# A vision tower's tokens, attention and quantised feed-forward in one program: first three tiles embedded in float32, deeper x and output buffers, one factor moved to GpSimd, new orders

## The chip, the cores and the metric

The kernel runs on all 8 cores of one Trainium2 chip. Each core takes 16 of the 128 images and never talks to the others, so all eight run the same program on different data. The time is that of the slowest core, in microseconds of the device. The page and the trace below show core 1, the slowest of the profiled execution. Engine names are those of the profile: PE is TensorE, DVE VectorE, ACT ScalarE, POOL GpSimd, and SP is the queue that issues the transfers.

## The reference, cut to what matters

Each image of 3x224x224 gives 196 patches of 768 numbers. The reference computes, in float32:

```
h = patches @ W.T + b                                  # 768 -> 256, per patch
h = h + attention(layernorm(h))                        # local half: causal over 196, 8 heads of 16
                                                       # global half: 4 patches compressed to 1, causal over 49
                                                       # both projected, gated by a softmax over 2, concatenated
h = h + ffn(layernorm(h))                              # 256 -> 1024 (silu(gate) * up) -> 256
# in ffn each matmul takes an activation quantised per row
#   scale = 127 / clip(max|x|, 1e-5);  xq = clip(round(x * scale)) / scale
# and a weight quantised to -1, 0, 1 by the mean of its absolute values
```

## The kernel before, in words

A core has 3136 patch rows, cut into 25 tiles of 128 rows (the last has 64). Every engine's work is written out by hand as one long list of calls, and each call waits on semaphores for its inputs and for the buffers it overwrites. Five such lists stand beside each other (SP, PE, ACT, DVE, POOL). An engine never leaves its own order, so a call that waits holds back all that follows it on its list.

**Embedding.** The product of x (768 deep, six blocks of 128) and W is made from split operands. ACT rounds x to a short float32 form (`x_high`, line 1852), DVE (tiles 0 to 6) or POOL (tiles 7 on) subtracts to get the rest (`x_low`, lines 2465 and 3331), and the same is done once for W (`w_high`, 1844, and `w_low`). PE then makes 18 products of 256 columns for each tile: `embed_high` 12 of them (lines 580 and 583) and `embed_low` six (line 591). x comes through three buffers of 384 KB (`XT = 3`), and `load_x(t)` on SP (line 336) waits until the rest of tile t-3 has been made. Until the first `exp` writes there, W lies in the buffer `pt0`, which the rows call `pt`.

**First layer norm.** DVE adds the bias (`keep_h`) and takes statistics (`stats1`, `moments1`). POOL makes the factors (`factors1`): for tiles 0 to 6 it negates the mean, adds epsilon, raises to -1/2 and multiplies (lines 3261, 3251, 3253, 3266), and ACT normalises with scale and bias. From tile 7 on it only adds epsilon and raises, and POOL normalises with mean and factor (line 3275). PE turns the result (line 601), ACT copies it.

**Attention.** Two images make a pair. PE projects q and k (line 611) and v (622), and compresses four patches to one (633). Those products have plain float32 operands. The q and k are cut into three bf16 parts by ACT, DVE and POOL, and many small transfers (`spread_part`, `spread_global`) lay them out for the score products. 20 slots (16 images, 4 global groups) run through scores, maximum (DVE 2593), shifts (split by POOL, placed by a transfer), turned scores, `exp` (ACT 1940), cutting of the future (POOL 3315), weighing (PE 747, 753) and output projection (782).

**Feed-forward.** Batches of three tiles are gated, normalised and quantised. For each tile PE makes four products of 512 columns for each half (line 803), ACT the silu (2006), DVE the product with it (2465), then `scale_product`: the largest absolute value (2724), a clip and a reciprocal (2468, 2729) and the factor `pinv` that scales the result back (2468, the row with `w_floor`). ACT quantises (2016), a transfer turns the tile, DVE casts it (2737), PE multiplies with the last weight (811), ACT scales by `pinv` (`scale_down`, 2025) into one of two output buffers, POOL adds h (`add_residual`, 3350), SP stores. `exp` and silu need different tables of ACT, so each change between them in ACT's list costs an ACT_TABLE_LOAD.

Of the kernel before, what the change touches and what calls it, by code (L numbers as in the profile page):

```python
# [9 lines left out]
ALU = mybir.AluOpType  # L10
# [71 lines left out]
XT = 3  # L82
XB = 2
ON_ACT = 7
ON_DVE = 7
# [51 lines left out]
SEMAPHORES = """bias_tok_in qkv_in comp_in proj_in raw0_in raw1_in raw2_in tok0_in tok1_in stk0 stk1 stkg shift0 shift1 out0 out1  # L137
# [12 lines left out]
def build(nc, a, out):  # L150
    ctx = ExitStack()
    with ctx:  # L152
# [26 lines left out]
        w_floor = sb("w_floor", [P, 1], F32)  # L179
# [84 lines left out]
        res = sb("res", [P, 2, E], F32)  # L264
# [18 lines left out]
        ffw = (a["ffn_gate"], a["ffn_up"], a["ffn_down"])  # L283

# [18 lines left out]
        def _(sp):  # L303
            def load_tok(j):

                k = slice(j * KP // 2, (j + 1) * KP // 2)
                sp.dma_start(w_tok[:, k, :], a["w_tok"][:, k, :]).then_inc(S[f"tok{j}_in"], 16)

# [81 lines left out]
            def store(t):  # L390
# [3 lines left out]
                sp.dma_start(o_dram[t * P:t * P + n, :], res[0:n, t % 2, :]).then_inc(S[f"out{t % 2}"], 16)  # L394

            load_x(1)
            load_x(0)
            load_tok(0)
            load_tok(1)
            load_x(2)  # L400
            load_bias_tok()
            load_x(4)
            load_x(3)
            load_weight(0)
            load_x(5)
            load_x(6)
            load_x(7)
            load_proj()
            load_x(8)
            load_qkv()  # L410
            load_x(9)
            load_weight(1)
            load_x(10)
            load_comp()
            key_ones()
            load_x(11)
            load_weight(2)
            spread_part(1, True)
            spread_part(0, False)
            load_x(12)  # L420
# [3 lines left out]
            spread_global(0, 1, True)  # L424
            spread_global(0, 0, False)
            spread_global(0, 1, False)
            load_x(13)
            spread_part(3, True)
            spread_part(2, True)
            spread_part(2, False)  # L430
            place_shifts(0)
            spread_part(3, False)
            load_x(15)
            place_shifts(1)
            place_shifts(2)
            load_x(14)
            spread_part(4, False)
            spread_part(5, True)
            place_shifts(3)
            spread_part(5, False)  # L440
            spread_part(4, True)
            place_shifts(4)
            spread_global(1, 1, True)
            load_x(16)
            spread_global(1, 0, True)
            load_x(17)
            spread_global(1, 0, False)
            spread_global(1, 1, False)
            place_shifts(5)
            spread_part(6, True)  # L450
            spread_part(6, False)
            spread_part(7, True)
            spread_part(7, False)
            load_x(18)
            turn_prod(0)
            load_x(19)
            place_shifts(6)
            turn_prod(1)
            load_x(20)
            turn_prod(2)  # L460
            place_shifts(7)
            store(0)
            store(1)
            place_shifts(8)
            store(2)
            spread_part(8, True)
            turn_prod(3)
            load_x(21)
            spread_part(9, True)
            place_shifts(9)  # L470
            turn_prod(4)
            spread_part(9, False)
            turn_prod(5)
            spread_part(8, False)
            store(3)
            load_x(22)
            store(5)
            load_x(23)
            store(4)
            spread_global(2, 0, True)  # L480
            turn_prod(6)
            spread_part(10, True)
# [4 lines left out]
            load_x(24)  # L487
            spread_part(11, False)
            spread_part(10, False)
            turn_prod(8)  # L490
            place_shifts(10)
# [1971 lines left out]
        def _(dve):  # L2463
# [215 lines left out]
            def ln2_scales(b):  # L2679
# [9 lines left out]
                if b == 0:  # L2689
                    dve.wait_ge(S["scaled"], 10)  # L2690
# [920 lines left out]
```

## Time and profile before

| | us |
|---|---|
| runs | 343.37 and 358.27, median 350.82 |
| profiled execution | 341.94, of which the span of core 1 is 340.1 |
| spans of the eight cores | 335.4 to 340.1 |
| PE, DVE, ACT, POOL busy | 298.5, 274.3, 244.3, 225.9 |
| PE, DVE, ACT, POOL share of the span | 88%, 81%, 72%, 66% |
| read from HBM, written | 15.02 MB, 3.21 MB |

The profiled execution takes 1.84 us more than the span of its slowest core. Shares are averages over very different stages (a head in which little has arrived, a long middle, a tail with only feed-forward), so they have to be read stage by stage. A matmul's record includes the time until its result has drained, so neighbouring records overlap and a sum of durations is more than the time they take. The price of one is the distance from start to start.

### The profile page before, as it was taken

How to read it: one execution, taken by the hardware profiler on the slowest of the kernel's cores; microseconds unless marked ns; L12 is line 12 of the kernel's file. 1: busy time of each engine (PE TensorE's matmuls, PEld its weight loads, DVE VectorE, ACT ScalarE, POOL GpSimd, SP SyncE). 2: the span in 40 equal slices, each digit the busy share in tenths (PEclk: the TensorE clock that was granted, in tenths of full speed). 3: DMA queues.
4: the chain of work that ended last, by engine and by line, in shares of the span. 5: the costliest groups of instructions: out<-in, count | busy, mean ns of one | idle time of the engine just before them, and what ended most of it. 6: DMA issues, size and time to landing. Idle time of an engine off the chain costs nothing. (4 is left out here: it accounts for less than half of the span.)

```text
span 340.1 us, 9086 instructions; the slowest of 8 cores (335.4 to 340.1 us)
## 1 busy us (share of the span) xinstructions
PE 298.5 (88%) x3088; PEld 231.1 (68%) x3088; DVE 274.3 (81%) x735; ACT 244.3 (72%) x504; POOL 225.9 (66%) x389
## 2 busy tenths in 40 slices
PE   0896989999999999999999999999899998665855
PEld 0895888787888677777867677787676775532423
DVE  1597269677787999998889998685999998899990
ACT  3251843237664978989978768876888999899961
POOL 6055689979988767869777864998747417473122
PEclk9999699999999999999999999999999999997987
DMA  7867996932343755035724697246334203312472
GB/s 192 255 186 189 299 193 141 157 89 74 105 108 93 133 122 127 26 71 117 164 81 85 120 119 122 51 83 63 76 83 92 68 4 63 83 28 63 86 147 54
DMA packets 57311, 37.52 MB, mean 110 GB/s; under 512 B 37058, under 2 KB 53426, under 8 KB 56882
## 3 DMA queue, kind: packets, MB, share of 16 engines
q1 hardware_dynamic: 57266, 36.95, 50.6%
q8 instruction: 25, 0.41, 0.5%
q14 instruction: 20, 0.16, 0.2%
HBM read 15.02 MB, written 3.21 MB: 54 GB/s over the span
## 5 line engine op out<-in xcount | busy, mean ns | idle before, releaser
L2593 DVE TENSOR_REDUCE nmax<-bank 68x2 f32<-68x392 f32 (+2 forms) x104 | 59.0, 591 | 8.2 <-PE bank L685 4.4
L803 PE MATMUL bank<-w_up,zt 128*128 128x512 bf16 (+1 forms) x200 | 51.1, 387 | 5.2 <-ACT zt L1995 4.1
L1940 ACT ACTIVATE pt<-bank 128x392 f32<-128x392 f32 (+2 forms) x112 | 47.2, 473 | 10.8 <-PE bank L718 7.4
L580 PE MATMUL bank<-w_hi,x_hi 128*128 128x256 f32 (+1 forms) x150 | 41.3, 308 | 9.4 <-ACT w_hi L1844 8.9
L583 PE MATMUL bank<-w_lo,x_hi 128*128 128x256 f32 (+1 forms) x150 | 39.5, 296 | 0.6 <-DVE w_lo L2465 0.6
L3350 POOL TENSOR_TENSOR res<-res,h 128x256 f32<-128x256 f32 (+1 forms) x25 | 18.4, 741 | 29.9 <-ACT res L2025 29.9
L2006 ACT ACTIVATE sg<-bank,au 128x512 f32<-128x512 f32 (+1 forms) x50 | 33.4, 687 | 6.3 <-PE bank L803 5.3
L580 PEld LDWEIGHTS bank<-w_hi,x_hi 128*128 128x128 f32 (+1 forms) x150 | 30.4, 202 | 10.1 <-ACT x_hi L1852 8.9
L1852 ACT CAST x_hi<-xt 128x768 fp32r<-128x768 f32 (+1 forms) x25 | 20.4, 819 | 22.5 <-DMA xt<-in_x 16.0
L3331 POOL TENSOR_TENSOR x_lo<-xt,x_hi 128x768 fp32r<-128x768 f32 (+1 forms) x18 | 31.9, 1775 | 5.6 <-ACT x_hi L1852 4.4
L2465 DVE TENSOR_TENSOR prod<-bank,sg 128x512 f32<-128x512 f32 (+1 forms) x50 | 33.0, 679 | 2.4 <-ACT sg L2006 2.2
L3315 POOL TENSOR_SCALAR_AFFINE_SELECT pt<-pt 128x1024 f32<-128x1024 f32 (+1 forms) x32 | 29.4, 934 | 7.9 <-ACT pt L1940 7.6
L803 PEld LDWEIGHTS bank<-w_up,zt 128*128 128x128 bf16 (+1 forms) x200 | 17.8, 99 | 23.4 <-issue 5.6
L811 PE MATMUL bank<-w_dn,ptt 128*128 128x256 bf16 (+1 forms) x200 | 28.3, 290 | 5.9 <-DVE ptt L2737 5.7
L2016 ACT ACTIVATE p<-prod,pq 128x1024 int16<-128x1024 f32 (+1 forms) x25 | 28.8, 1151 | 3.5 <-DVE pq L2729 3.4
L2724 DVE TENSOR_REDUCE pq<-prod 128x1 f32<-128x1024 f32 (+1 forms) x25 | 30.2, 1210 | 1.2 <-ACT res L2025 0.5
L583 PEld LDWEIGHTS bank<-w_lo,x_hi 128*128 128x128 f32 (+1 forms) x150 | 30.2, 202 | 1.0 <-DVE w_lo L2465 0.9
L811 PEld LDWEIGHTS bank<-w_dn,ptt 128*128 128x128 bf16 (+1 forms) x200 | 19.7, 104 | 12.6 <-issue 5.6
L3275 POOL TENSOR_SCALAR ln<-h,mv,rs 128x256 f32<-128x256 f32 (+1 forms) x18 | 24.7, 1372 | 0.8
L591 PE MATMUL bank<-w_hi,x_lo 128*128 128x256 f32 (+1 forms) x150 | 24.5, 300 | 0.6 <-POOL x_lo L3331 0.6
L3340 POOL TENSOR_TENSOR pr_room<-pr_room,gw 128x256 f32<-128x256 f32 (+1 forms) x25 | 15.6, 625 | 13.9 <-DVE gw L2465 13.9
L591 PEld LDWEIGHTS bank<-w_hi,x_lo 128*128 128x128 f32 (+1 forms) x150 | 20.5, 192 | 1.7 <-POOL x_lo L3331 0.7
(170 smaller groups left out, 827.6 us busy)
## 6 DMA issues: line engine op xcount, KB each, us to landing
xt<-in_x SPq DMA_DIRECT2D x24, 384.0 KB, 4.5
ks<-part SPq DMA_DIRECT2D x48, 98.0 KB, 3.8
qs<-part SPq DMA_DIRECT2D x48, 98.0 KB, 3.5
out<-res SPq DMA_DIRECT2D x24, 128.0 KB, 2.1
gqs<-gpart SPq DMA_DIRECT2D x24, 49.0 KB, 2.4
gks<-gpart SPq DMA_DIRECT2D x24, 49.0 KB, 2.5
prod<-in_ffn_gate SPq DMA_DIRECT2D x1, 1024.0 KB, 8.7
pr_room<-in_ffn_up SPq DMA_DIRECT2D x1, 1024.0 KB, 12.6
```

The costliest lines, as they stand in the source:

```text
L580: mm(o, x_hi[:, t % XB, k, 0:n], w_hi[:, k, :], start=(k == 0), stop=False)
L583: m = mm(o, x_hi[:, t % XB, k, 0:n], w_lo[:, k, :], start=False, stop=False)
L591: m = mm(bank[b][0:n, 0:E], x_lo[:, t % XB, k, 0:n], w_hi[:, k, :], start=False, stop=(k == KP - 1))
L803: m = mm(bank[b][0:n, :], zt[:, t % 2, k, 0:n], w_up[:, k, c:c + HALF], start=(k == 0), stop=(k == 1))
L811: m = mm(bank[b][0:n, 0:E], ptt[:, t % 2, k, 0:n], w_dn[:, k, :], start=(k == 0), stop=(k == NK - 1))
L1940: act.activation(dst, src, ACT.Exp, scale=HD ** -0.5).then_inc(S["exp_ready"], 1)
L2006: act.activation(sg[0:n, half, :], bank[b][0:n, :], ACT.Silu, scale=au[0:n, s, 0, i:i + 1]).then_inc(S["sg_ready"], 1)
L2465: return dve.tensor_tensor(o, x0, x1, op)
L2593: dve.tensor_reduce(o, i, AX_X, ALU.max, negate=True).then_inc(S["s_read"], 1)
L2724: dve.tensor_reduce(pq[0:n, b, 0:1], prod[0:n, t % 2, :], AX_X, ALU.max, apply_absolute_value=True).then_inc(S["pmax_ready"], 1)
L3315: pool.affine_select(out=m, in_=m, compare_op=ALU.is_ge, fill=0.0, base=0, pattern=[[0, m.shape[1]], [1, m.shape[2]]], channel_multiplier= ...
L3331: pool.tensor_tensor(x_lo[:, t % XB, :, 0:n], xt[:, t % XT, :, 0:n], x_hi[:, t % XB, :, 0:n].bitcast(F32), ALU.subtract).then_inc(S["x_lo_ ...
```

## The change

1. `DIRECT = 3`: tiles 0, 1 and 2 are no longer split. PE multiplies x and W as plain float32 operands, six products of 256 columns for each tile. `x_high` and `x_low` of these tiles are gone, and `w_high`, `w_low` still run for the tiles behind. W arrives in three transfers of 256 KB and the first x tile in three of 128 KB.
2. `XT = 4` buffers for x. `load_x(t)` waits for the rest of tile t-4, or for the finished product where that tile is a direct one. `RS = 3` output buffers.
3. `pinv` leaves `scale_product` on DVE, and POOL makes it in `scale_back` from the clipped maximum, which gives the same value. `w_floor` is gone.
4. `factors1` makes all four operations for every tile, and POOL's `normalise1` takes scale and bias.
5. All five lists are in a new order.

```diff
-XT = 3
+XT = 4
 XB = 2
+RS = 3
 ON_ACT = 7
+DIRECT = 3
...
             def load_tok(j):
-                k = slice(j * KP // 2, (j + 1) * KP // 2)
+                k = slice(2 * j, 2 * j + 2)
...
+            def load_first(j):
+                k = slice(2 * j, 2 * j + 2)
+                sp.dma_start(xt[:, 0, k, :], x[0, :, k, :]).then_inc(S[f"xk{j}_in"], 16)
...
             def load_x(t):
-                free(sp, S["x_lo_ready"], t - XT + 1)
+                if t - XT >= DIRECT:
+                    sp.wait_ge(S["x_lo_ready"], t - XT - DIRECT + 1)
+                elif t >= XT:
+                    sp.wait_ge(S["tok_ps"], t - XT + 1)
...
+            def embed_direct(t, b):
+                n = tile_rows(t)
+                if t:
+                    pe.wait_ge(S[f"x_in{t % XT}"], x_value(t))
+                for k in range(KP):
+                    if t == 0 and k % 2 == 0:
+                        pe.wait_ge(S[f"xk{k // 2}_in"], 16)
+                        pe.wait_ge(S[f"tok{k // 2}_in"], 16)
+                    m = mm(bank[b][0:n, 0:E], xt[:, t % XT, k, 0:n], w_tok[:, k, :], start=(k == 0), stop=(k == KP - 1))
+                m.then_inc(S["tok_ps"], 1)
...
-                ts(pq[0:n, b, 5:6], pq[0:n, b, 0:1], au[0:n, s, 3, i:i + 1], w_floor[0:n, :], ALU.mult, ALU.max).then_inc(S["pinv_ready"], 1)
...
-                if t < ON_ACT:
-                    pool.tensor_tensor(nm1[0:r, b], zero[0:r, 0, 0:1], mv1[0:r, b, 0], ALU.subtract).then_inc(S["nm1_ready"], 1)
-                rstd(rs1[0:r, b], mv1[0:r, b, 1], ve1[0:r, b], "ve1_ready", "rstd1", t)
...
+                layernorm_factors(mv1[0:r, b, 1], mv1[0:r, b, 0], ve1[0:r, b], nm1[0:r, b], rs1[0:r, b], nb1[0:r, b],
+                                  ("ve1_ready", "nm1_ready", "rstd1", "nb1_ready"), t)
...
+            def scale_back(t):
+                _, s, i = in_batch(t)
+                n, b = tile_rows(t), t % 4
+                pool.wait_ge(S["pclip_ready"], t + 1)
+                pool.tensor_tensor(pq[0:n, b, 5:6], pq[0:n, b, 1:2], au[0:n, s, 3, i:i + 1], ALU.mult).then_inc(S["pinv_ready"], 1)
```

The heads of three of the new lists, before and after:

```
SP before    x1 x0 W0 W1 x2 bias x4 x3 ffn_gate x5 x6 x7 proj(6) x8 qkv x9 ffn_up x10 comp key_ones(2) x11 ffn_down spread...
SP after     W1 W2 x0a W0 x0b x0c x1 bias x2 x3 x4 x5 qkv x6 x7 x8 x9 ffn_gate x10 ffn_up comp proj(6) x11 x12 x13 spread... ffn_down ...
PE before    tiles 0-3, high4 turn0 low4 high5 turn1 low5 tile6 total0 tile7 turn2 turn3 high8 qk0 qk1 turn4 setup high9 v0 ...
PE after     direct 0-2, tile3 tile4 high5 high6 low5 low6 turn0 high7 turn1 high8 high9 turn2 turn3 low7 qk0 qk1 v0 low8 ...
POOL before  consts f0 f1 f2 f3 x_low7 f4 x_low8 f5 f6 low_part0 x_low9 x_low10 low_part1 f7 x_low11 norm7 ...
POOL after   consts f0 f1 f2 x_low7 f3 f4 f5 x_low8 x_low9 low_part0 f6 x_low10 low_part1 x_low11 x_low12 ...
```

In ACT's list the changes between `exp` (with the gate's) and silu number 22 before and 22 after. Behind the last `exp` of a score there are five before (silu 17, gate 7, silu 18, gate 8, silu 19) and three after (silu 17, gates 7 and 8 together with silu 18 ahead of them, silu 19). PE weighs the last slot with 36 of 50 halves of the up product issued before, and 36 after.

## Rows read from the trace of the kernel before

**Rows 1.** Windows of 20 us; columns stand in the first line.

```profile
core 1: us, PE busy (x) PEld busy (x) DVE busy (x) ACT busy (x) POOL busy (x), PEclk, DMA share, GB/s
0.00:20.00 20.00, 10.44 (x63) 10.18 (x64) 8.82 (x18) 6.91 (x8) 6.78 (x30) 1.00 0.79 221
20.00:40.00 20.00, 16.22 (x110) 14.84 (x110) 12.17 (x33) 9.78 (x22) 11.55 (x27) 0.83 0.82 214
40.00:60.00 20.00, 18.49 (x138) 16.98 (x137) 15.99 (x29) 9.79 (x28) 17.76 (x18) 1.00 0.87 185
120.00:140.00 20.00, 19.51 (x275) 15.67 (x274) 19.15 (x55) 17.50 (x36) 14.03 (x26) 1.00 0.44 106
220.00:240.00 20.00, 19.54 (x243) 16.26 (x231) 13.55 (x42) 13.61 (x38) 17.69 (x30) 1.00 0.51 71
300.00:320.00 20.00, 13.77 (x74) 6.64 (x72) 18.89 (x57) 18.86 (x35) 8.95 (x18) 0.91 0.25 58
```

**Rows 2.** Timeline of ACT, head: start, duration, instruction, idle time before it.

```profile
6.50 1.56 ACT L1852 CAST x_hi<-xt 128x768 fp32r<-128x768 f32 x2 [4.43 <-DMA xt<-in_x]
9.51 0.83 ACT L1844 CAST w_hi<-pt 128x768 fp32r<-128x768 f32 x1 [0.72 <-DMA pt<-in_w_tok]
33.00 0.83 ACT L1852 CAST x_hi<-xt 128x768 fp32r<-128x768 f32 x1 [6.82 <-DMA xt<-in_x]
```

**Rows 3.** Timeline of PE, head.

```profile
8.94 0.55 PE L580 MATMUL bank<-w_hi,x_hi 128*128 128x256 f32 x1 [8.94 <-ACT w_hi L1844]
12.62 1.48 PE L591 MATMUL bank<-w_hi,x_lo 128*128 128x256 f32 x6
18.30 0.88 PE L591 MATMUL bank<-w_hi,x_lo 128*128 128x256 f32 x6
34.48 0.66 PE L601 MATMUL bank<-id_f,ln 128*128 128x128 f32 x2 [3.78 <-ACT ln L1830]
37.50 2.58 PE L611 MATMUL bank<-lnq,w_qkv 128*128 128x392 f32 x4
45.87 2.90 PE L633 MATMUL bank<-lnr,w_qkv 128*128 128x196 f32 x16
```

**Rows 4.** Windows of 2 us, head, columns as in Rows 1.

```profile
14.00:16.00 2.00, 2.00 (x12) 2.00 (x12) 1.69 (x3) 0.00 (x0) 0.00 (x0) 1.00 0.99 288
16.00:18.00 2.00, 2.00 (x19) 2.00 (x19) 1.55 (x4) 0.83 (x1) 0.00 (x0) 1.00 0.87 261
34.00:36.00 2.00, 1.52 (x7) 1.55 (x8) 0.00 (x0) 2.00 (x9) 2.00 (x3) 0.50 0.94 294
36.00:38.00 2.00, 2.00 (x9) 1.83 (x9) 0.00 (x0) 1.88 (x6) 1.58 (x6) 0.50 1.13 287
38.00:40.00 2.00, 2.00 (x5) 1.00 (x4) 0.20 (x1) 0.90 (x2) 0.19 (x1) 0.58 0.88 277
```

**Rows 5.** Timeline of POOL and, last row, of DVE in the head.

```profile
20.51 0.18 POOL L3261 TENSOR_TENSOR nm<-zero,mv 128x1 f32<-128x1 f32 x1
21.63 0.19 POOL L3266 TENSOR_TENSOR nb<-nm,rs 128x1 f32<-128x1 f32 x1
57.88 0.20 POOL L3251 TENSOR_TENSOR ve<-mv,eps 128x1 f32<-128x1 f32 x1
58.83 1.80 POOL L3275 TENSOR_SCALAR ln<-h,mv,rs 128x256 f32<-128x256 f32 x1
29.95 1.03 POOL L3266 TENSOR_TENSOR nb<-nm,rs 128x1 f32<-128x1 f32 x1
29.66 1.27 DVE L2468 TENSOR_SCALAR prod<-prod,w_scale 128x2048 f32<-128x2048 f32 x1
```

**Rows 6.** Timeline of DVE near the end.

```profile
326.33 0.26 DVE L2468 TENSOR_SCALAR pq<-pq,au,w_floor 128x1 f32<-128x1 f32 x1
326.50 0.42 DVE L2737 CAST ptt<-pti 128x1024 bf16<-128x1024 int16 x1
```

**Rows 7.** Groups of ACT: times, busy us, mean ns, idle before.

```profile
L2006 ACT ACT_TABLE_LOAD x11 | 14.1, 1283 | 0.2
```

More of the change, by code:

```diff
@@ L2022, in scale_down @@
                 act.wait_ge(S["pinv_ready"], t + 1)
-                free(act, S[f"out{t % 2}"], 16 * (t // 2))
+                free(act, S[f"out{t % RS}"], 16 * (t // RS))
                 n = tile_rows(t)
-                act.activation(res[0:n, t % 2, :], bank[b][0:n, 0:E], ACT.Copy, scale=pq[0:n, t % 4, 5:6]
+                act.activation(res[0:n, t % RS, :], bank[b][0:n, 0:E], ACT.Copy, scale=pq[0:n, t % 4, 5:6]
                                ).then_inc(S["dn_read"], 1)
-            x_high(0)
@@ new lines, in _ @@
+            keep_values(0, 1)
+            x_high(13)
+            high_part(2, 6)
+            high_part(3, 4)
+            x_high(14)
+            keep_global_values(0, 3)
+            keep_ln1t(7, 4)
+            keep_values(1, 2)
+            keep_ln1t(8, 5)
+            keep_ln1t(9, 4)
+            keep_ln1t(10, 7)
+            high_part(4, 5)
+            high_part(5, 6)
+            exp(0, 0, 2)
+            exp(0, 1, 5)
+            exp(0, 2, 7)
+            exp(0, 3, 1)
+            exp(0, 4, 2)
@@ L2165, in _ @@
-            keep_out(6, 7)
+            silu(2, 0, 3)
+            silu(2, 1, 7)
+            exp(5, 5, 1)
+            exp(6, 0, 5)
+            quantise(1)
+            exp(6, 1, 7)
+            exp(6, 2, 2)
+            normalise2(3)
+            exp(6, 3, 4)
+            keep_out(5, 1)
+            normalise2(4)
+            normalise2(5)
+            scale_down(0, 2)
+            quantise(2)
+            keep_ln1t(13, 5)
+            keep_out(6, 1)
+            x_high(18)
+            exp(7, 0, 2)
@@ L2192, in _ @@
+            x_high(19)
+            scale_down(2, 0)
+            keep_ln1t(14, 4)
+            silu(4, 1, 5)
+            quantise(3)
+            keep_out(7, 0)
+            keep_ln1t(15, 5)
+            keep_heads(6, 6)
+            keep_z(5, 4)
+            high_part(8, 2)
+            quantise(4)
+            silu(5, 0, 6)
+            high_part(9, 0)
+            keep_heads(7, 7)
+            exp(8, 0, 6)
+            exp(8, 1, 7)
+            exp(8, 2, 0)
             exp(8, 3, 6)
-            exp(8, 4, 4)
+            exp(8, 4, 7)
@@ L2402, in _ @@
-            keep_out(19, 4)
+            keep_heads(18, 0)
+            scale_down(13, 6)
+            keep_out(19, 1)
             normalise2(18)
@@ new lines, in _ @@
+            negated_max(10, 4, 0)
+            rest_global(2, 5)
+            product(7, 1, 1)
+            negated_max(10, 5, 6)
+            ln2_max(9)
+            ln2_max(10)
+            ln2_max(11)
+            keep_prod_t(6)
+            product(8, 0, 7)
+            ln2_scales(3)
+            up_scales(3)
+            product(8, 1, 1)
+            scale_product(7)
+            keep_h(19, 3)
+            rest_part(10, 6)
+            scale_product(8)
+            product(9, 0, 0)
+            product(9, 1, 3)
@@ L3418, in _ @@
             gated_add(5)
-            factors1(13)
+            scale_back(0)
+            scale_back(1)
             cut_future(4, 1)
@@ L3542, in _ @@
             add_residual(16)
+            scale_back(18)
+            scale_back(19)
+            scale_back(20)
             add_residual(17)
```

3226 lines of the change are left out of this document (1580 added, 1646 removed).

## The prediction, made before the changed kernel had run

> **What bounds the kernel now.** I read the windows first, because the shares of the whole span mix three stages [rows 1]. The reader should see that the engine close to 20 of 20 us changes. In the head (0 to 40 us) none is: PE is busy for 10.44 and 16.22 us, and the transfers take about 0.8 of their engines. From 40 to 300 us PE is the fullest in most windows (18.49, 19.51, 19.54), with POOL at 17.76 and 17.69 in two of those rows and DVE at 19.15 in the third. In the tail PE falls to 13.77 while DVE and ACT both stand at 18.9. So a saving on DVE counts in the tail, a saving on PE in the middle, and in the head what counts is when things arrive.
>
> Then I read the head event by event. PE's first product starts at 8.94 us, when ACT has rounded half of W [rows 3]. Later it sits idle for 3.78 us until 34.48, waiting for a normalised tile from ACT [rows 3]. ACT itself had waited 6.82 us for an x tile, until 33.00 [rows 2]. In SP's list that x8 stands behind the six small projection loads. PE's granted clock is at 0.50 (1.2 GHz) after this stall and back only during 38 to 40 us [rows 4].
>
> The sum is made against the profiled execution: 341.94 us, span 340.1. It lies 8.9 us under the median of the two runs shown (350.82), which are 14.9 us apart, and 1.4 us under the lower one. About 2%, or 7 us, is what a measurement of this kernel can tell from no change.
>
> **A, the start.** Before, 768 KB of x had arrived when ACT began at 6.50 us, and all 1536 KB of x1, x0 and W when it took the second half of W at 9.51 [rows 2]: 3.9 ns per KB. The new queue needs W1, W2, x0a and W0 for the first product, 896 KB, so it starts near 6.50 + 128 x 0.0039 = 7.0 us. ACT and DVE are out of that path.
>
> The new product costs more. The plain float32 products of the compression show 16 records of 196 columns in 2.90 us [rows 3]. The program writes one compression as eight products (four row offsets by two halves), so each is two records. Less 0.16 us of drain that makes 0.171 us per record, for 256 columns 0.224, and 0.447 us per product. At half clock the four records of 392 columns in 2.58 us [rows 3] give, less the same drain, 0.605, for 256 columns 0.395, and 0.79 per product; doubling the first gives 0.89. I take 0.85. A tile costs six of these: 2.7 us at full and 5.1 us at half clock. A split tile costs 18 short products. Six of them take 1.48 us at half and 0.88 at full clock [rows 3], with drain, so 0.12 each at full clock and 2.1 us for a tile.
>
> Before, tile 2 is finished at 18.30 + 0.88 = 19.2 us [rows 3]. The clock went up near 15.7 us: the window of 14 to 16 has 12 products, the next one 19, and that spacing shows it, not the clock's column, which has 1.00 in both [rows 4]. That is 6.8 us after the first product. New, 6.8 us after 7.0 would be 13.8, but PE no longer waits for the other operand behind its first product, so I take 12.8. By then 5.8 / 0.85 = 6.8 products are done, and the other 11.2 take 5.0 us. Tiles 0 to 2 end at 17.8, a gain of **1.3 us**. If the clock goes up at 11 us the gain is 2.3. If it stays down through all three tiles they end at 7.0 + 15.3 = 22.3, a loss of 3.1. The three `x_high` and three `x_low` are covered: ACT and DVE have more than half of the first 20 us free [rows 1].
>
> **B, the stall in the head.** x8 and x9 now stand ahead of all feed-forward and projection loads, and a fourth buffer lets x7 be requested when tile 3 is split instead of tile 4. If the stall goes whole, it returns 3.78 us of idle PE and the half clock behind it: half of the 1.52 + 2.0 us busy between 34 and 38 and 0.42 of the 2.0 up to 40 [rows 4], 2.6 us. That is 6.4 us at most. What is late next is the transfers. They fill 0.79, 0.82 and 0.87 of the first three windows [rows 1], some 50 us of work in 60. Nearly all of it but the 1 MB of ffn_down must precede the first scores, and SP now issues x11, x12 and x13 ahead of the first spreads. Each of those waits for the rest of the tile four before it, and the spreads for the scores wait behind. I take off 2 us for that: **4.4 us**, between 0 and 6.4.
>
> **C, the middle.** POOL gets more work. `factors1` with four operations takes from 20.51 to 21.63 + 0.19, 1.31 us; with two, from 57.88 to about 58.73, where the next starts after its wait at 58.83, so 0.85 to 0.95 [rows 5]. That is 0.4 us for each of 18 tiles, 7.2 us. `scale_back` is one operation on one column, 0.19 us like the last of the factors [rows 5], 25 times, 4.8 us. Together POOL gains 12 us on 225.9. Its windows at 17.7 of 20 [rows 1] receive 3 or 4 tiles' share there, so 18.5 to 19. A pull forward of the head by 5 us squeezes them further. I take a loss of **1.5 us**, between 0 and 5. A gain is excluded, as this only adds work to an ordered list. The relief of DVE is covered by PE in these windows. It would count only where DVE stands at 19.15 [rows 1], and I cost it at nothing. Bias and scale in place of mean and factor change no duration of `normalise1`.
>
> A single `scale_back` need not cost 0.19 us. The multiplication of 0.19 us took 1.03 at 29.95, ending at 30.98, while a DVE operation on two thousand elements ran from 29.66 to 30.93 [rows 5]. The Trainium skill, SBUF — State Buffer, section Who interferes with whom, says that such a DVE instruction holds a port that it shares with GpSimd, and the other one blocks for its whole length. This speaks against moving any step to GpSimd. By that rule a `scale_back` can wait out a DVE cast of 0.42 us; if all 25 did, the sum would be up to 10.5 us worse. Here the row agrees that a POOL operation can be held.
>
> New orders by themselves may give or take. The number of table loads is the same, and so is the work issued before the last slot, so I cost them at nothing with 3 us either way.
>
> **D, the tail.** Near the end DVE's `pinv` takes 0.17 us from its start to the next (326.33 to 326.50) [rows 6]. Nine tiles are scaled from 280 us on, 1.5 us. Two table loads fewer behind the last scores save ACT 2 x 1.28 us [rows 7], but DVE at 18.89 of 20 stands beside it [rows 1], so only 0.5 counts. The third output buffer I cost at nothing. A `scale_down` now needs POOL, which has 11 of 20 us free there [rows 1]. Sum **2.0 us**, between 0.5 and 4.
>
> **The sum.** 341.94 - 1.3 - 4.4 + 1.5 - 2.0 = 335.7, so **336 us** (336.0 to give the unknown orders their due).
>
> **The rivals.**
>
> *The stall only moves.* The transfers bind the head: scores wait for the spreads behind x11 to x13. For it speaks a DMA share of 0.87 in 40 to 60 us. Against it speak 1 MB moved behind the first spreads and 0.18 of the first 40 us left free. B gives nothing: 341.94 - 1.3 + 1.5 - 2.0 = 340.1 us.
>
> *Everything lands.* A 2.3, B 6.4, D 4, C costs nothing: 341.94 - 12.7 = 329.2 us. For it speaks that nothing else in the head's windows is full. Against it speaks POOL.
>
> *The clock stays down.* The direct tiles run whole at half clock: A is a loss of 3.1, the sum 340.1. The four float32 records at 37.50 ran while the clock came back [rows 3, 4], which speaks against it.
>
> *POOL becomes the bound, and the result is slower.* Place: 40 to 160 us and 220 to 240, where `x_low`, `normalise1` and the cuts feed PE. It decides from the point where POOL's demand per 20 us passes PE's 19.5. Then its whole added 12 us lies on the path and the head's gain is lost in the queue: 341.94 + 12 - 2.0 - 1.3 = 350.6 us. With half of it, 344.6. For it speak the two windows of 17.7 [rows 1]. Against it speak 8.45 idle us of POOL in 20 to 40, to which early steps can move, and 5.97 in 120 to 140 [rows 1].
>
> **How the numbers follow.** Chances: forecast (333 to 338.5) 0.42; everything lands 0.19; stall only moves or clock stays down 0.26; POOL bound 0.13, of which 0.09 is slower by over 2%. Over 2% faster means under 335.1. That takes everything lands and a little over half of the forecast, 0.42. Slower by over 2%, above 348.8, has 0.09. The rest is 0.49. For 8 in 10 the range takes in the middle between forecast and the best case at the bottom, 329.5, and half of POOL's price above, with the 1.4 us of the lower run over the profiled execution, 346.
>
> **What would show each step.** A: first product near 7 us, 36 records of 256 columns on the direct line, end of tile 2 near 17.8, and the clock at 1.00 by 13 us. B: no idle PE over 1.5 us before 50 us, no 0.50 windows there, and the compression's first product well ahead of 45.87. C: POOL at 18.5 or more in 40 to 120 us, its busy total near 238, PE's waits on POOL under 2 us. D: no `w_floor` row on DVE, DVE busy near 267, five table loads become three behind the last scores. The prediction is wrong if PE shows a new stall of several us before the first scores, if PE waits for `x_lo`, `ln` or cuts of POOL in the middle, or if ACT's `scale_down` waits for `scale_back`.

## The result, and the profile after

The changed kernel is slower. Its median is 354.23 us (11 runs) beside 350.62 us for the kernel before (10 runs), and the ratio is 1.031, with an interval of 1.026 to 1.035. The medians stand closer than that, because executions in which some cores ran at a lower clock, five of the ten of the kernel before, are left out of every ratio here. I had forecast 336 us. The profiled execution took 353.32 us (span 351.6); before it was 341.94.

The first reading is the page's line of busy time, for the changed kernel (core 5, its slowest):

```profile
PE 304.7 (87%) x3070; PEld 233.0 (66%) x3070; DVE 275.1 (78%) x706; ACT 244.1 (69%) x501; POOL 222.3 (63%) x450
```

Over the whole span no engine has become the bound. POOL's sum, which I expected near 238, fell from 225.9 to 222.3. In the head the stall is gone. The timeline of PE on core 5 (start, duration, instruction, idle before) answers to [rows 3]:

```profile
7.61 10.70 PE L598 MATMUL bank<-pt,xt 128*128 128x256 f32 x36 [7.61 <-DMA pt<-in_w_tok]
17.96 0.47 PE L609 MATMUL bank<-w_hi,x_hi 128*128 128x256 f32 x1
...
42.39 1.93 PE L662 MATMUL bank<-lnr,w_qkv 128*128 128x196 f32 x10 [0.76 <-ACT lnr L1895]
```

The three direct tiles are done by 18.3 us, and the compression starts at 42.39. The 45.87 of [rows 3] is of core 1, and the cores of one execution differ here by several us: core 1 went from 45.87 to 39.37, core 5 from 42.73 to 42.39, and the median of the eight from 43.0 to 40.7, 2.3 us earlier. PE's idle time at 34 us is gone. It was 3.78 us on core 1, but 1.0 to 3.8 over the cores, 2.1 in the median, and is 0.3 to 0.8 now. The loss comes behind that. Windows of 20 us on core 5, columns as in [rows 1]:

```profile
20.00:40.00 20.00, 18.77 (x148) 17.66 (x148) 11.38 (x29) 11.83 (x26) 12.95 (x29) 1.00 0.92 263
40.00:60.00 20.00, 17.69 (x132) 15.77 (x131) 19.12 (x38) 7.80 (x18) 16.64 (x14) 1.00 0.81 215
60.00:80.00 20.00, 16.80 (x224) 12.83 (x226) 15.86 (x40) 9.89 (x26) 18.13 (x48) 1.00 0.62 130
100.00:120.00 20.00, 16.81 (x181) 12.00 (x180) 16.38 (x45) 14.16 (x31) 13.11 (x25) 0.91 0.55 109
180.00:200.00 20.00, 18.17 (x134) 13.27 (x134) 19.49 (x46) 15.74 (x31) 12.40 (x21) 1.00 0.36 79
240.00:260.00 20.00, 18.65 (x216) 12.57 (x215) 17.31 (x43) 15.64 (x35) 11.99 (x25) 0.91 0.41 82
300.00:320.00 20.00, 12.61 (x66) 7.73 (x66) 16.66 (x54) 15.83 (x26) 9.33 (x20) 0.84 0.33 65
```

From 20 to 40 us PE is busy for 18.77 (18.83 in the mean of the cores, 17.32 before). Then it falls below the 18.5 to 19.5 of [rows 1]: 17.69, 16.80 and 16.81, and its clock drops twice between 100 and 260 us. DVE is nearly full in two of these windows (19.12 and 19.49), and POOL stands at 18.13 from 60 to 80 us. In the windows at 100 and 240 us PE starves with free engines around it.

### The profile page after: what moved, and what is told of

Read it like the earlier page. It is cut to its first block and busy times, and to the rows that moved or that the text cites. A ratio compares the mean times of both kernels' runs of the same rounds, so it can differ in the third digit from the quotient of the medians.

```text
span 351.6 us, 9103 instructions; the slowest of 8 cores (342.5 to 351.6 us)
## 1 busy us (share of the span) xinstructions
PE 304.7 (87%) x3070; PEld 233.0 (66%) x3070; DVE 275.1 (78%) x706; ACT 244.1 (69%) x501; POOL 222.3 (63%) x450
## 5 line engine op out<-in xcount | busy, mean ns | idle before, releaser
L832 PE MATMUL bank<-w_up,zt 128*128 128x512 bf16 (+1 forms) x200 | 55.8, 421 | 8.5 <-ACT zt L2016 4.7
L832 PEld LDWEIGHTS bank<-w_up,zt 128*128 128x128 bf16 (+1 forms) x200 | 19.9, 106 | 31.3 <-issue 14.1
L609 PE MATMUL bank<-w_hi,x_hi 128*128 128x256 f32 (+1 forms) x132 | 34.4, 297 | 1.0 <-ACT x_hi L1873 1.0
L840 PE MATMUL bank<-w_dn,ptt 128*128 128x256 bf16 (+1 forms) x200 | 28.2, 289 | 7.3 <-DVE ptt L2752 6.9
L1873 ACT CAST x_hi<-xt 128x768 fp32r<-128x768 f32 (+1 forms) x22 | 17.8, 815 | 20.8 <-DMA xt<-in_x 16.1
L612 PE MATMUL bank<-w_lo,x_hi 128*128 128x256 f32 (+1 forms) x132 | 32.3, 282 | 0.0
L2037 ACT ACTIVATE p<-prod,pq 128x1024 int16<-128x1024 f32 (+1 forms) x25 | 28.7, 1148 | 3.0 <-DVE pq L2745 3.0
L840 PEld LDWEIGHTS bank<-w_dn,ptt 128*128 128x128 bf16 (+1 forms) x200 | 19.5, 103 | 13.7 <-DVE prod L2483 5.3
L609 PEld LDWEIGHTS bank<-w_hi,x_hi 128*128 128x128 f32 (+1 forms) x132 | 24.7, 187 | 2.1 <-ACT x_hi L1873 1.0
L612 PEld LDWEIGHTS bank<-w_lo,x_hi 128*128 128x128 f32 (+1 forms) x132 | 24.8, 188 | 0.1
L3252 POOL TENSOR_TENSOR ve<-mv,eps 128x1 f32<-128x1 f32 (+2 forms) x34 | 6.9, 203 | 27.7 <-DVE mv L2572 22.0
L3255 POOL TENSOR_TENSOR rs<-ve,half_neg 128x1 f32<-128x1 f32 (+2 forms) x34 | 21.6, 635 | 0.0
L620 PE MATMUL bank<-w_hi,x_lo 128*128 128x256 f32 (+1 forms) x132 | 20.8, 295 | 0.0
```

The lines of the kernel that those rows point to most:

```text
L609: mm(o, x_hi[:, t % XB, k, 0:n], w_hi[:, k, :], start=(k == 0), stop=False)
L612: m = mm(o, x_hi[:, t % XB, k, 0:n], w_lo[:, k, :], start=False, stop=False)
L832: m = mm(bank[b][0:n, :], zt[:, t % 2, k, 0:n], w_up[:, k, c:c + HALF], start=(k == 0), stop=(k == 1))
L840: m = mm(bank[b][0:n, 0:E], ptt[:, t % 2, k, 0:n], w_dn[:, k, :], start=(k == 0), stop=(k == NK - 1))
L2037: act.activation(p16[0:n, t % 2, :], prod[0:n, t % 2, :], ACT.Copy, scale=pq[0:n, t % 4, 3:4]).then_inc(S["p16_ready"], 1)
```

## Experiments: is it a part, or the order?

**All parts in the old order.** The change has four parts and new lists for five engines. This kernel takes every part, but keeps the order of before.

```diff
 @block.gpsimd      (the list of before, and in it:)
+            scale_back(0)     # where tile 0's clip had ended before, and so for 25 tiles
 @block.tensor
-            embed_high(0, 0)
-            embed_low(0, 0)
+            embed_direct(0, 0)
```

> All parts of the change (direct tiles in thirds, four x and three output buffers, the back-scaling factor on GpSimd, the new factors and form of normalise1) but in the order of the kernel before on every engine; scale_back(t) stands on GpSimd where the clip of tile t ended before. Theory 'the new order gives the gain away': the parts keep their 4 to 6 us, ratio to the kernel before 0.975 to 0.99, some 342 to 347 us. Rival 'a part is guilty' (a wait on GpSimd's factor, or work put onto GpSimd): ratio 1.01 to 1.03, 354 to 361 us.

It took 338.12 us, ratio 0.982 (0.977 to 0.988). It beats both kernels. The parts save 6.2 us, and the new order then costs 1.031 / 0.982, which is 5.0% or 17 us (3.9 to 6.0% by the ends of the two intervals), with the same instructions: both pages count 3070, 706, 501 and 450 on PE, DVE, ACT and POOL. The page's line for this kernel (core 3), and windows of its core 5, to stand beside those above:

```profile
PE 299.7 (89%) x3070; PEld 231.6 (69%) x3070; DVE 267.8 (80%) x706; ACT 242.0 (72%) x501; POOL 222.3 (66%) x450
```

```profile
40.00:60.00 20.00, 18.95 (x145) 16.46 (x144) 15.80 (x35) 7.83 (x24) 18.81 (x27) 1.00 0.94 183
60.00:80.00 20.00, 20.00 (x314) 16.56 (x313) 16.72 (x40) 10.32 (x30) 16.73 (x39) 1.00 0.49 97
100.00:120.00 20.00, 19.43 (x176) 14.75 (x176) 17.47 (x51) 16.56 (x33) 16.64 (x33) 1.00 0.72 118
180.00:200.00 20.00, 19.68 (x176) 15.18 (x175) 19.69 (x49) 15.08 (x27) 13.83 (x30) 1.00 0.69 119
240.00:260.00 20.00, 19.87 (x291) 14.45 (x290) 19.27 (x53) 18.13 (x35) 11.49 (x29) 1.00 0.48 92
```

Window for window PE is fuller: 20.00 beside 16.80, 19.43 beside 16.81. DVE does the same 706 instructions in 267.8 us here and in 275.1 in the new order (269.1 and 274.6 in the mean of the cores).

To see where the time goes I summed, in windows of 10 us, PE's busy time multiplied by its granted clock, as a mean over the eight cores. This is PE's work done by a time, in us at full clock; the columns behind the first are differences from it.

```
by us   all parts, old order   before   changed   new head only
 40            29.8             -2.8     +1.6        +1.3
 60            48.8             -3.7     +0.3        -0.9
 90            78.6             -4.3     -4.8        -8.7
110            97.7             -4.2     -4.7        -9.9
120           107.3             -4.3     -7.2       -10.0
190           175.3             -4.5     -7.8       -10.3
200           185.2             -4.5     -9.1       -10.4
240           224.1             -4.4     -8.7        -9.5
250           234.0             -5.0    -10.6       -10.1
280           262.6             -4.4    -10.6        -9.6
```

The kernel before keeps its distance of 4.4 us, which is the head's gain. The changed kernel is level at 60 us. It then loses 5 us until 90, 2.5 at 110 to 120, 1.3 at 190 to 200 and 1.9 at 240 to 250, and the tail adds some 5. Each column is one execution. The kernel below that differs from the changed one in the tail alone stands at -1.4, -7.1 and -9.5 at 60, 90 and 120 us, so the height of a column is good to some 2.5 us. Its steps repeat better: 5.7 us from 60 to 90, 2.3 from 110 to 120 and 1.5 from 190 to 200, but only 0.7 from 240 to 250.

**The parts one by one.**

> Old order, parts A and B alone: direct products of three tiles in thirds, four x and three output buffers; the back-scaling factor on VectorE, the old factors and form of normalise1. Theory 'the head is the gain': ratio 0.98 to 0.99, nearly all of the 0.982 of all parts in the old order, first exponentials 2 us ahead of the kernel before. Rival 'the gain comes from VectorE's and GpSimd's relief': ratio 0.995 or more.

Direct tiles, thirds and buffers alone, old order: ratio 0.986 (0.978 to 0.995), 4.7 us.

> The kernel before with part C alone: the factors of every tile on GpSimd give the bias too, and normalise1 multiplies and adds in place of subtracting and multiplying; order unchanged. Theory 'the form is what shortens normalise1': its mean falls from 1.38 to about 0.55 us, GpSimd's sum by 4 to 8 us, and the time by 0 to 2 us (ratio 0.995 to 1.0). Rival 'the new neighbours on VectorE shortened it': the mean stays at 1.2 us or more and GpSimd's sum rises by 6 us or more.

```diff
-                pool.tensor_scalar(ln1[...], h[...], mv1[0:n, b, 0], rs1[0:n, b], ALU.subtract, ALU.mult)
+                pool.tensor_scalar(ln1[...], h[...], rs1[0:n, b], nb1[0:n, b], ALU.mult, ALU.add)
```

Ratio 0.997 (0.992 to 1.001). The group on POOL in the kernel before, and in this one without its last, shorter tile (busy us, mean ns):

```profile
L3275 POOL TENSOR_SCALAR ln<-h,mv,rs 128x256 f32<-128x256 f32 (+1 forms) x18 | 24.7, 1372 | 0.8
L3262 POOL TENSOR_SCALAR ln<-h,rs,nb 128x256 f32<-128x256 f32 x17 | 10.8, 637 | 0.7
```

In the kernel before, the 18 calls took 1.37 us in the mean, here 0.63, with the order unchanged. The form alone halves it; that is the pair of operations together with its two operands of one column, which no run takes apart. POOL's sum fell by 6.3 us to 219.6, although `factors1` makes two operations more for 18 tiles.

> The kernel before with part D's factor alone: the back-scaling factor of each tile is a 128x1 product on GpSimd, not a second operation behind the clip on VectorE; order unchanged. Theory: VectorE's chain of the tail is 9 times 0.17 us shorter, the time 0 to 2 us shorter, ratio 0.995 to 1.0. Rival 'GpSimd waits for the clip and holds up its list': ratio 1.005 to 1.015.

Ratio 0.998 (0.993 to 1.003). POOL's sum rose by 5.6 us, DVE's fell by 3.3, and no effect on the time is clear of the interval.

> The new order with the direct tiles and buffers, but the back-scaling factor on VectorE and the old factors and form of normalise1. Theory 'order and parts add up': slower than the changed kernel by 1 to 3 us, ratio 1.033 to 1.04. Rival 'the new order and the new operations clash': faster than the changed kernel, ratio under 1.025.

Ratio 1.044 (1.037 to 1.050). The new order loses with the old operations too, and more. So order and parts do not clash. The two parts left out here seem to be worth more in the new order (1.031 beside 1.044) than in the old (0.982 beside 0.986), and both of them bear on GpSimd's list.

## Experiments: which stretch of the order?

Five kernels have all parts and change from one order to the other at one point: each engine's list is one order's up to there, and the rest in the other's sequence.

> All parts of the change; the new order on every engine as far as the exponentials of the first slot need it, and from there the order of the kernel before. Theory 'the order ahead of the first exponential loses the head's lead, and no more' (first exponential at 72.9 against 72.0 us): ratio 0.995 to 1.01, and slower than the all-old order by about 5 us. Rival 'the loss lies behind it': ratio as the all-old order, 0.975 to 0.99.

> The changed kernel with the old order up to the exponentials of slot 0 on every engine, and the new order behind them. Theory 'half of the order's loss is ahead of the third slot' (the changed kernel ends slot 2's exponentials 6.8 us behind the same parts in the old order): 5 to 8 us faster than the changed kernel, ratio 1.005 to 1.015. Rival 'the new order behind needs the new head's work, the lead is lost again': ratio 1.025 to 1.035.

> All parts; the new order up to the exponentials of slot 10, the old one from there. Theory 'the loss is made in many small holes all along' (TensorE's work stands 9 us behind the old order's at 210 us, 11 at 270): ratio 1.008 to 1.018. Rival 'the head is all of it': as the kernel with the new head alone, 1.013, or above; rival 'the second half makes it': 0.99 to 1.0.

> The changed kernel with the new order up to tile 16's sigmoids, and the old order from there. Theory 'the tail's new order costs 6 to 7 us' (between the sigmoids of tiles 20 and 21 it takes 11.3 us, the old order 4.7): 5 to 8 us faster than the changed kernel, tiles 20 and 21 4 to 6 us apart, ratio 1.005 to 1.015. Rival 'the tail is late because the projections before it are late': ratio 1.025 to 1.035 with the hole still there.

> All parts of the change; the order of the kernel before up to the exponentials of slot 17, and the new order from there to the end. Theory 'the tail's new order (the gate's exponential of batch 7 behind tile 18's sigmoids) opens a hole of some 6 us': 5 to 7 us slower than the all-old order, ratio 0.99 to 1.01. Rival 'the hole is only what the late middle leaves': within 2 us of the all-old order.

```
kernel                               ratio    interval
old order throughout                 0.982    0.977 to 0.988
new to slot 0, then old              1.013    1.008 to 1.019
new to slot 10, then old             1.017    1.012 to 1.023
new to tile 16, then old             1.019    1.002 to 1.036
new throughout                       1.031    1.026 to 1.035
old to slot 0, then new              1.015    1.001 to 1.029
old to slot 17, then new             1.017    1.013 to 1.021
```

Nothing here can be added up. Against the old order a new head alone costs 3.2%, a new tail alone 3.6%, the new order throughout 5.0%. The traces say why: the mixed kernels pay at their seam. In the kernel with the new tail, the ends of slot 17's and slot 18's exponentials lie 21.6 us apart (median of the cores); in the old order throughout it is 11.6, in the new 11.8. With the old head and the new rest, slot 0 ends its exponentials 1.0 us behind the old order, slot 1 already 5.1. What these runs do show is that the new order of the first 80 us, with its seam, is enough for a loss: behind it the old order runs without losing much more, as the last column of the table above shows (-8.7 at 90, -9.6 at 280). My theory of a loss confined to one stretch fell.

## Experiments: which wait?

**In the tail.** The changed ScalarE list has the gate's exponential of batch 7 behind tile 18's sigmoids. POOL's waits from 290 to 330 us begin with (in total, times, longest):

```profile
POOL pr_room L3340 <- DVE gw L2483: 10.4, 1, 10.4
```

> The changed kernel with one edit: the gate's exponential of batch 7 on ScalarE and its weights on VectorE ahead of tile 18's first sigmoid and product, as before. Theory 'the saved table loads cost the tail': the wait of GpSimd for the gate weights (10.5 us in the changed kernel) shrinks by 3 us and the time falls by 2 to 5 us, ratio 1.015 to 1.025. Rival 'the projections of tiles 22 to 24 and the logits are late, the gate only follows': the time stays within 1 us, ratio 1.03.

POOL's wait fell to 7.3 us, another of its waits in that stretch grew from 1.3 to 4.7, and the time did not fall: 1.036 (1.029 to 1.042). So the place of the gate is not the price, as the rival had it; that the late projections are, is argued and not shown. The sigmoids of tiles 20 and 21 start 11.3 us apart in the changed kernel and 4.2 in the old order. The kernel with the old tail brings them to 4.3 us, but mostly by starting tile 20 later: from the end of slot 17's exponentials to tile 24's scaling it takes 67.0 us beside 68.7 by medians over the cores, 68.2 beside 68.9 by means. A hole of 7 us was worth 1 to 2.

**The first slot.** From the first maximum to the first exponential the changed kernel takes 18.3 us (55.4 to 73.7, means over the cores), the old order with all parts 10.5 (56.4 to 66.9).

> The changed kernel with three calls moved: on VectorE the copy of slot 0's shifts ahead of the maxima of slot 1, on SyncE's queue the key's rows of ones ahead of x tile 11, and the placing of slot 0's shifts ahead of the last spread of part 3. Theory 'the first exponential waits for a copy that stands in line behind maxima that PE computes later' (the transpose is done at 65.06, its copy starts at 68.1, the first exponential at 72.9): the first exponential at 69.5 to 70.5, the time 1 to 3 us shorter, ratio 1.02 to 1.03. Rival 'something else is as late': the first exponential stays at 72 to 73.

```diff
 @block.vector
+            keep_shifts(0, 7)
             negated_max(1, 0, 3)
 @block.sync
+            key_ones()
             load_x(11)
 ...
+            place_shifts(0)
             spread_part(3, False)
```

The same three calls are gone from their later places, which the cut does not show.

The copy moved from 12.5 to 9.2 us behind the first maximum, and the first exponential stayed at 18.2 behind it. On PE the score products of slot 0 are queued behind those for the maxima of slots 1 and 2, two projections and several transposes. Ratio 1.028 (0.998 to 1.058).

> The changed kernel with slot 0 put first on all engines at once: the shift copy on VectorE, the rows of ones and the placing on SyncE's queue, the split on GpSimd, the score products on TensorE ahead of tile 10's transpose, the exponentials on ScalarE ahead of its copies. Theory 'the late first slot is the head's loss': from the first maximum to the first exponential 11 to 13 us and not 18, and the time 3 to 6 us shorter, ratio 1.012 to 1.022. Rival 'the work that is moved back is missing later': the first exponential earlier, slot 3's as before, ratio 1.028 or more.

Now the first exponential comes 13.9 us after the first maximum, and slot 2 ends at 88.5 us beside 84.1 (means). Of these 4.4 us, 1.7 are a later start of the whole: counted from the first maximum, slot 2 ends after 31.4 us beside 28.7, and 21.4 in the old order. Ratio 1.039 (1.030 to 1.047). What was moved back for slot 0 was missing for slots 1 and 2.

**The hole at 60 us and the clock.** On core 1 of the changed kernel PE waits 0.74 us for tile 7's normalisation and 1.21 us for slot 0's split, and then runs at half clock. Core 5 has the same two waits and keeps the whole clock. From 60 to 70 us five of the eight cores were granted 0.66 to 0.88, three 1.00. Windows of 2 us, core 1:

```profile
58.00:60.00 2.00, 1.43 (x11) 1.05 (x9) 2.00 (x3) 0.58 (x1) 1.71 (x7) 1.00 0.50 105
60.00:62.00 2.00, 0.62 (x5) 0.36 (x5) 1.85 (x8) 1.07 (x4) 1.76 (x9) 1.00 0.68 151
62.00:64.00 2.00, 2.00 (x22) 1.09 (x20) 0.33 (x1) 0.54 (x2) 1.75 (x6) 0.54 1.10 138
64.00:66.00 2.00, 2.00 (x23) 1.46 (x23) 0.92 (x3) 0.00 (x0) 1.32 (x5) 0.50 1.11 116
```

> The changed kernel with two moves and nothing else: on GpSimd the factors and the normalisation of tile 8 go behind the split of slot 0's shifts (tile 7's normalisation right behind its factors), on TensorE the transpose of tile 8 goes behind the first two products of slot 1. Theory 'TensorE starves for 2 us between 59 and 62, and its clock is then half for 6 to 8 us': the two waits (0.74 us for tile 7's normalisation, 1.21 us for the split) are gone, the clock stays whole between 60 and 70, slot 2's exponentials end 3 to 6 us earlier, ratio 1.01 to 1.02. Rival 'the clock falls for other holes as well': slot 2's exponentials within 2 us of the changed kernel, ratio 1.025 to 1.035.

Ratio 1.026 (1.015 to 1.037). PE's clock held from 60 to 70 us in five of the eight cores, where it had in three, but PE was idle at 68 to 70 us in its place (0.51 of 2 us busy on core 1), and slot 2 ended no earlier.

> The changed kernel with 20 products added that nothing reads (128x256 from w_hi, into a bank that the next call overwrites), 8 ahead of tile 7's transpose and 12 ahead of slot 0's shift transpose, just where TensorE has nothing to do. No wait is taken away. Theory 'the half clock is the larger half of the price': clock whole between 60 and 70, slot 2's exponentials 2 to 4 us earlier, ratio 1.015 to 1.025. Rival 'the waits are the price and the clock costs little': slot 2's exponentials within 1 us, ratio 1.03.

```diff
+            def keep_busy(b, times):
+
+                for _ in range(times):
+                    mm(bank[b][:, 0:E], w_hi[:, 0, 0:P], w_hi[:, 0, :], start=True, stop=True)
 ...
+            keep_busy(4, 8)
             turn_ln1(7, 4)
             pe.wait_ge(S["h_ready"], 12)
+            keep_busy(7, 12)
             turn_shifts(0, 7)
```

The clock did stay up, at 1.00 on seven of the eight cores. Window 60 to 70 us on core 7, in the changed kernel and then with the added products:

```profile
60.00:70.00 10.00, 7.83 (x69) 5.60 (x68) 6.65 (x15) 2.20 (x7) 8.18 (x27) 0.67 0.75 108
```

```profile
60.00:70.00 10.00, 9.91 (x107) 8.64 (x108) 8.10 (x26) 2.20 (x7) 8.96 (x27) 1.00 1.00 194
```

Slot 2's exponentials ended at 84.4 us (median of the cores) beside 84.6, and the ratio is 1.032 (1.023 to 1.041). Counted from the first maximum slot 2 ended after 27.7 us beside 28.2 (medians), so the half clock costs about 0.5 of the 7 us that this stretch loses to the old order (21.3), and nothing that shows in the time. Again my theory fell: the fall of the clock is mostly a sign of the starving, not its price.

**Whom PE waits for in the first stretch.** PE's waits, all that end from 40 to 280 us on core 5 (in total, times, longest), the changed kernel and then the old order with all parts:

```profile
PE bank L776 <- POOL pt L3315: 3.0, 4, 1.3
PE bank L724 <- POOL mpart L3308: 1.2, 1, 1.2
PE bank L630 <- POOL ln L3275: 1.2, 2, 0.7
```

```profile
PE bank L776 <- POOL pt L3326: 1.0, 3, 0.4
```

From 55 to 90 us alone PE waits 4.0 us in the changed kernel (mean of the cores), and 3.5 of them end with an operation of GpSimd: its cuts 1.5, the split of slot 0's shifts 1.1, a normalisation 0.8. In the old order it waits 0.1 us there in all. So in this stretch GpSimd's order is on the path, though GpSimd has less work than before. How many of the 5 us are its, no run shows; the hole filled above only moved the wait.

**The hole at 112 us.** This one could be taken hold of. Core 1 of the changed kernel, timeline of DVE, then of POOL, then of PE:

```profile
110.37 0.68 DVE L2486 TENSOR_SCALAR au<-zq,w_inv 128x3 f32<-128x3 f32 x1
110.96 1.85 DVE L2486 TENSOR_SCALAR au<-zq,w_scale 128x3 f32<-128x3 f32 x1
112.72 1.12 DVE L2487 TENSOR_SCALAR au<-au,w_inv 128x3 f32<-128x3 f32 x1
113.76 0.75 DVE L2483 TENSOR_TENSOR pr_room<-bank,b_o 128x260 f32<-128x260 f32 x2
...
110.98 1.80 POOL L3331 TENSOR_TENSOR x_lo<-xt,x_hi 128x768 fp32r<-128x768 f32 x1
112.74 1.08 POOL L3315 TENSOR_SCALAR_AFFINE_SELECT pt<-pt 128x1024 f32<-128x1024 f32 x1
...
114.28 1.89 PE L832 MATMUL bank<-w_up,zt 128*128 128x512 bf16 x8 [2.64 <-issue]
```

Three operations on three columns take 3.5 us. The second ends at 112.81, where POOL's subtraction ends (112.78); the third at 113.84, where its cut ends (113.82). Behind them stands the copy that frees PE's bank, and PE waits 2.64 us.

> The changed kernel with one call moved: on VectorE the three scalings of batch 0 go behind the gate's weights of batch 1. In the changed kernel these 128x3 operations took 0.7, 1.85 and 1.12 us beside a subtraction of 1.8 us on GpSimd, the copy of tile 4's projections came behind them, and TensorE waited 2.6 us. Theory 'this wait is a part of the loss': the wait is under 1 us, tile 0's sigmoid 1 to 2.5 us earlier, ratio 1.022 to 1.028. Rival 'the next wait takes its place': ratio 1.028 to 1.034.

```diff
             keep_projections(3, 7)
-            up_scales(0)
             keep_projections(4, 5)
             keep_projections(5, 4)
             gate_logits(1)
+            up_scales(0)
             negated_max(7, 3, 6)
             gate_weights(1)
```

The call went behind the gate's logits of batch 1 and ahead of its weights, not behind them as the expectation says. Ratio 1.019 (1.013 to 1.025), 350.36 us. One moved call gives 1.2% back, the only repair that did. PE's wait of 2.6 to 2.9 us (over the cores) is gone, but one of 1.2 to 1.4 us for a maximum of VectorE stands behind it now. The three operations took 0.5 us, and tile 0's sigmoid was 1.0 us earlier. The lead over the changed kernel then grew: 1.8 us at tile 12, 3.7 at tile 24 (medians over the cores of one execution each; by means 1.4 and 2.7).

> The changed kernel with one wait added and no call moved: GpSimd waits ahead of tile 16's subtraction until VectorE's three scalings of batch 0 are done. Theory 'the GpSimd instruction beside them is what makes them long': the second and third operation take about 0.2 us each (1.85 and 1.12 before), TensorE's wait of 2.6 us falls under 1 us, ratio 1.017 to 1.027, GpSimd's own pause (about 1 us) costs nothing. Rival 'their place in the list makes them late, whatever runs beside them': the operations stay above 1 us and the ratio at 1.03; rival 'GpSimd's pause costs as much': operations short, ratio 1.03.

```diff
 @block.gpsimd
+            pool.wait_ge(S["floor_ready"], 1)
             x_low(16)
```

Core 1 of this kernel, DVE, POOL and PE:

```profile
112.17 0.67 DVE L2486 TENSOR_SCALAR au<-zq,w_inv 128x3 f32<-128x3 f32 x1
112.76 0.21 DVE L2486 TENSOR_SCALAR au<-zq,w_scale 128x3 f32<-128x3 f32 x1
112.89 0.22 DVE L2487 TENSOR_SCALAR au<-au,w_inv 128x3 f32<-128x3 f32 x1
...
113.19 1.81 POOL L3331 TENSOR_TENSOR x_lo<-xt,x_hi 128x768 fp32r<-128x768 f32 x1 [0.37 <-DVE au L2487]
...
113.54 1.89 PE L832 MATMUL bank<-w_up,zt 128*128 128x512 bf16 x8
...
116.78 0.39 PE L609 MATMUL bank<-w_hi,x_hi 128*128 128x256 f32 x1 [1.12 <-DVE nmax L2609]
```

With VectorE's list unchanged, the two operations take 0.21 and 0.22 us. So it is the neighbour on GpSimd that makes them long. PE's wait of 2.64 is gone, and one of 1.1 us, which the changed kernel has not, comes 3 us behind it, on all eight cores. In the profiled execution tile 24 was scaled 3.2 us earlier than in the changed kernel by the median of the cores (341.9 beside 345.1), but the slowest core, which sets the time, was 1.2 us later (352.8 beside 351.6). The time was 355.75 us in the median (354.54 at the lowest) beside 354.23 for the changed kernel, and there is no ratio. So a gain in time is not shown, and the rival that GpSimd's pause costs as much stands.

The same small scalings are long near another stretch of loss. Core 5 of the changed kernel, DVE and then POOL:

```profile
188.14 1.35 DVE L2702 TENSOR_SCALAR zq<-zq 128x3 f32<-128x3 f32 x1
190.16 1.79 DVE L2486 TENSOR_SCALAR au<-zq,w_inv 128x3 f32<-128x3 f32 x1
...
187.63 1.84 POOL L3331 TENSOR_TENSOR x_lo<-xt,x_hi 128x768 fp32r<-128x768 f32 x1
190.11 1.82 POOL L3331 TENSOR_TENSOR x_lo<-xt,x_hi 128x768 fp32r<-128x768 f32 x1
```

Both end within 0.03 us of the subtraction beside them, and all eight cores show the same durations. In the old order these two took 0.88 and 0.49 us. At 244.5 and 246.1 us they are long once more (1.44 and 0.87 us, in the old order 0.17 and 1.36). But at 134.9 us one took 1.58 us and no step of the table lies there, so a held operation is not always a price, and no run moved these.

## Why the prediction was wrong, step by step

- **A, the start**: right, if a little late. The first product is at 7.61 us (7.0 forecast), tile 2 ends at 18.3 (17.8), 36 records. Over the cores the end of tile 2 came 1.2 us earlier in the median, where 1.3 was forecast. Right too that the rounding of the first tiles was off the path.
- **B, the stall**: right that it goes; its size was read from one core. The 3.78 us and the half clock behind them were core 1's. The median of the cores was 2.1 us, and the clock fell on three of eight. A and B were forecast at 5.7 us, and A with the fourth x buffer and the third output buffer, x8 still behind the projection loads, measured 4.7, with an interval of 1.8 to 7.6. What x8's new place is worth by itself no run shows.
- **C, the factor on GpSimd**: sized well and without effect, 5.6 us of POOL (4.8 forecast). The rule by which each `scale_back` could be held for the length of a VectorE cast hardly bit: 24 of them took 217 ns in the mean, as the group below shows, where 190 had been taken. One took 888 ns, the median 189.

```profile
L3346 POOL TENSOR_TENSOR pq<-pq,au 128x1 f32<-128x1 f32 x24 | 5.2, 217 | 11.1 <-DVE pq L2467 11.1
```

- **C, "Bias and scale in place of mean and factor change no duration of `normalise1`"**: wrong. It went from 1.37 to 0.63 us, so POOL got lighter by 3.6 us and not heavier by 12. In time that part measured 1.1 us faster alone, with an interval that takes in zero, where C was taken as a loss of 1.5.
- **D, the tail**: forecast 2.0 us; the factor alone measured 0.8 (between a gain of 2.4 and a loss of 0.9). DVE's sum, expected near 267, came to 275.1; in the old order it was 267.8, so the order took that relief back. The table loads behind the last scores did become three from five, but their number in all is 22 before and after. The kernel with the gate moved forward has two more (503 ScalarE instructions, not 501), and no cost of them can be seen.
- **The sum of the parts**: 6.2 us forecast, 6.2 us measured (the 1.8% of the ratio; 4.3 to 8.1 by its interval). That it agrees so well is partly luck: C and D missed in opposite directions.
- **C, "New orders by themselves may give or take ... I cost them at nothing with 3 us either way"**: the step that failed. It cost 17 us. I argued from the same number of table loads and the same work issued before the last slot, that is, from amounts. But these lists fix which copy stands behind which wait, and an amount says nothing of that. I also read the order only around the steps that I priced. The upper end of 346 came from half of POOL's price and 1.4 us between runs, with nothing in it for the order, and 354.2 lies above it.
- **The rivals**: that POOL becomes the bound gave 350.6 us, near the result. Its reason, 12 us more work, did not occur, as POOL's sum fell; but the sign that the prediction named, PE waiting for normalised tiles and cuts of POOL, did appear from 55 to 90 us, through the order of POOL's list. The clock did not stay down in the direct tiles: their 36 records took 10.70 us, and 15.3 was the forecast for half clock. That the stall only moves is close in spirit, since the lead of the head was lost between 60 and 90 us, but hardly through the transfers; DMA's share was 0.62 from 60 to 80 us.

What is shown: the order costs the 17 us, the loss comes in several stretches, and in one of them (at 112 us) PE's wait comes from VectorE held up by GpSimd; moving VectorE's call gave 1.2% back. What stays open is how the first stretch (60 to 90 us) loses its 5 us. Moving the shift chain, the hole, the whole first slot or the clock gave nothing back. PE's waits there end almost all with GpSimd, which is argued from the trace and was not put to a run of its own.

## What to carry to other kernels

Where a change comes with new hand-written orders, the old order with the new operations is the first experiment, and in the forecast the order deserves a range of its own, as wide as the whole change. A stretch with free engines and a starving PE is an order problem; look in it for the small copy that frees a bank, and for what stands in front of it on its engine. A clock that falls behind such a hole need not be charged to it. And a stretch of the trace is compared core by core or by medians, as the cores of one execution lay 5 us apart in this head.

## What the runs showed of the hardware

- A `tensor_scalar` of 128x256 on GpSimd with subtract (mean) and multiply (factor) took 1.22 us in the median and 1.37 in the mean; with multiply (factor) and add (bias) 0.56 and 0.63, in the same order of calls.
- A VectorE `tensor_scalar` on 128x3 elements in SBUF took 0.2 us alone, and 1.85 and 1.12 us beside GpSimd instructions, ending within 0.03 us of their ends. The Trainium skill, SBUF — State Buffer, section Who interferes with whom, puts this down to a port that both engines share; this case's trace agrees, and in the direction opposite to that of [rows 5]: here the small instruction on VectorE is held.
- With the same two waits of 0.7 and 1.2 us, PE of the changed kernel was granted a clock of 0.66 on core 1 and of 1.00 on core 5 from 60 to 70 us.
